# A recommendation tower on one core: a field fetched by SyncE row by row, a ninth table partly gathered, products and layer 1 moved up, the last spread cut into pieces

### What is the reference?

```python
e = jnp.stack([tbl_0[ids[:, 0]], ..., tbl_25[ids[:, 25]]], axis=1)   # (512, 26, 128)
T = jnp.concatenate([dense[:, None, :], e], axis=1)                  # (512, 27, 128)
Z = jnp.einsum('bnd,bmd->bnm', T, T)
z = Z[:, iu0, iu1]                                                   # 351 pairs, i < j
h = jnp.concatenate([z, r_dense], axis=1)                            # (512, 479)
h = jnp.maximum(h @ W_top1 + b_top1, 0.0)                            # 512 wide
h = jnp.maximum(h @ W_top2 + b_top2, 0.0)                            # 256 wide
y = h @ W_top3
```

### Which lines change?

- The ninth table is picked for tiles 1 to 3 only; tile 0's rows of it are gathered by GpSimd. One field of the last tile is no longer gathered by GpSimd: SyncE reads the 128 ids into registers, eight at a time, and issues one DMA for each row, 48 of them among the loads of tables and 80 behind the loads of weights. GpSimd's count stays at 65.
- The order on TensorE: tile 0's products go ahead of the ninth table's matmuls, tile 1's products ahead of layer 1 of tile 0, tile 2's products ahead of layer 1 of tile 1; layer 1 of tile 2 begins before tile 3's products. Layer 1 of each tile sits in two PSUM buffers and its ReLU goes in halves.
- The products of the last tile are signalled in two halves, and the first two quadrants of its spread go in half pieces: six pieces for four.

```diff
@@ -31,14 +31,23 @@
 N1, N2 = 512, 256
 C1 = N1 // P
 
-FIELDS = [list(range(t > 0, NL + 1)) for t in range(NT)]
-SIZES = [[4, 4, 4, 4, 1], [4, 4, 4, 4], [4, 4, 4, 4], [4, 4, 4, 3, 1]]
+SPLIT = 2
+FIELDS = [list(range(SPLIT if t else 0, NL + SPLIT)) for t in range(NT)]
+SIZES = [[4, 4, 4, 4, 2], [4, 4, 4, 4], [4, 4, 4, 4], [4, 4, 4, 3, 1]]
 CHUNKS = [[FIELDS[t][sum(SIZES[t][:c]):sum(SIZES[t][:c + 1])] for c in range(len(SIZES[t]))] for t in range(NT)]
 TC = 4
 
+OWN_FIELD = CHUNKS[NT - 1][3][-1]
+LOADED = 8
+
 
 H = P // 2
 NP = H // 2
...
+
+
+WHOLE = [(q, 0, NP) for q in range(Q)]
+PIECES = [WHOLE] * (NT - 1) + [[(0, 0, NP // 2), (1, 0, NP // 2), (0, NP // 2, NP), (1, NP // 2, NP)] + WHOLE[2:]]
 
...
-
-        pL = [pT[i][:, 0:C1 // 2, :] for i in range(2)]
-        pG = ps("pG", [P, B])
+        pG = ps("pG", [P, C1, P])
+
+        pL = [[b[:, 0:C1 // 2, :] for b in (pT if t == NT - 1 else [pH, pG])] for t in range(NT)]
 
         def upper(words):
 
             return words.bitcast(BF16)[..., 1:2 * D:2]
 
-        def pick(o):
-
-            if o == NH - 1:
-                return pG[:, :]
-            n = B // H
-            return pZ[:, o % 4 * n:(o % 4 + 1) * n, :].rearrange("p a b -> p (a b)")
+        def pick(o, a, b):
+
+
+            if o < NH - SPLIT:
+                n = B // H
+                return pZ[:, o % 4 * n:(o % 4 + 1) * n, :].rearrange("p a b -> p (a b)")[:, a:b]
+            of = pG if o == NH - SPLIT else pH
+            return of[:, a // P:b // P, :].rearrange("p a b -> p (a b)")
 
         ids_in = sem("ids_in")
+        own_ids_in = sem("own_ids_in")
+        own_got = sem("own_got")
         ids_all_in = [sem(f"ids_all_in{o}") for o in range(NH)]
...
+            def fetch(first):
+
+                _, at = nc.values_load_multi_w_load_instructions(
+                    own_idx[:, first:first + LOADED], engines=[mybir.EngineType.SP], min_val=0,
+                    max_val=tables[OWN_FIELD].shape[0] - 1,
+                    skip_runtime_bounds_check_because="ids index this table in the reference")
+                for i in range(LOADED):
+                    p = first + i
+                    sp.dma_start(rows[p:p + 1, NT - 1, OWN_FIELD, :],
+                                 tables[OWN_FIELD][bass.ds(at[i], 1), :]).then_inc(own_got, 16)
+
             sp.dma_start(idx[:, :, :], ids).then_inc(ids_in, 16)
             sp.dma_start(raw[:, 0, 0:HEAD, :], small[0][:, 0:HEAD, :]).then_inc(head_in, 16)
             sp.dma_start(raw[:, 0, HEAD:HR, :], small[0][:, HEAD:HR, :]).then_inc(raw_in[0], 16)
@@ -208,12 +237,20 @@
                 sp.dma_start(raw[:, o % RAW, :, :], small[o]).then_inc(raw_in[o % RAW], 16)
                 if o == 1:
                     sp.dma_start(dnT[:, :], dense).then_inc(dense_in, 16)
+                if o == 2:
+                    sp.dma_start(own_idx[:, :], own_ids).then_inc(own_ids_in, 16)
+                if o == RAW:
+                    sp.wait_ge(own_ids_in, 16)
+                if o >= RAW:
+                    fetch((o - RAW) * LOADED)
             sp.dma_start(take_s[:, :], take).then_inc(take_in, 16)
             sp.dma_start(w1d_s[:, :], w1d).then_inc(w1_in, 16)
             sp.dma_start(w1z_s[:, :, :], w1z).then_inc(w1_in, 16)
             sp.dma_start(w2_s[:, :, :], w2.rearrange("(k p) n -> p k n", p=P)).then_inc(small_in, 16)
             sp.dma_start(b2_s[:, :], b2.broadcast_to([P, N2])).then_inc(small_in, 16)
...
@@ -231,6 +268,8 @@
             for t in range(NT):
                 for c, fields in enumerate(CHUNKS[t]):
                     for f in fields:
+                        if (t, f) == (NT - 1, OWN_FIELD):
+                            continue
                         pool.indirect_dma_start(
                             rows[:, t, f, :], None, tables[f],
                             bass.IndirectOffsetOnAxis(ap=idx[:, t, f:f + 1], axis=0)).then_inc(got[t][c], 16)
...
@@ -240,7 +279,10 @@
             def turn(t, c):
                 n = turn_of(t, c)
 
-                pe.wait_ge(got[t][c], 16 * len(CHUNKS[t][c]))
+                own = t == NT - 1 and OWN_FIELD in CHUNKS[t][c]
+                pe.wait_ge(got[t][c], 16 * (len(CHUNKS[t][c]) - own))
+                if own:
+                    pe.wait_ge(own_got, 16 * P)
                 if n >= 2:
 
                     pe.wait_ge(kept, n - 1)
...
                 for p in range(NP):
                     for c in range(2):
                         v = vec[:, t, c * H + 2 * p:c * H + 2 * p + 2, :]
                         last = pe.matmul(pZ[H * c:H * (c + 1), p, 0:2 * NV].rearrange("m (h n) -> m h n", h=2),
                                          v.rearrange("d h n -> d (h n)"), v[:, :, 0:NV], start=True, stop=True)
-                last.then_inc(dotted, 1)
+                    if p == NP - 1 or (t == NT - 1 and p == NP // 2 - 1):
+                        last.then_inc(dotted, 1)
 
             def sums(t, n):
 
...
-                    return pL[n // 2][:, n % 2, :], n % 2 == 0
-                return pH[:, n, :], n == 0
+                return pL[t][n // (C1 // 2)][:, n % (C1 // 2), :]
 
             def layer1_dense(t):
                 if t == 0:
                     pe.wait_ge(w1_in, 32)
                     pe.wait_ge(dense_in, 16)
...
+            def layer1(t, a=0, b=C1):
+
 
                 if t == 0:
                     pe.wait_ge(ones_done, 1)
-                pe.wait_ge(spread, (t + 1) * Q)
-                for n in range(C1):
+                pe.wait_ge(spread, pieces(t + 1))
+                for n in range(a, b):
                     for j in range(NJ):
-                        last = pe.matmul(sums(t, n)[0], w1z_s[:, j, n * P:(n + 1) * P], zT[:, t, j, :],
+                        last = pe.matmul(sums(t, n), w1z_s[:, j, n * P:(n + 1) * P], zT[:, t, j, :],
                                          start=False, stop=(j == NJ - 1), skip_group_check=True)
-                    if n == C1 - 1 or (t == NT - 1 and n == C1 // 2 - 1):
+                    if n % (C1 // 2) == C1 // 2 - 1:
                         last.then_inc(sum1, 1)
 
             def layer2_bias():
 
-                pe.wait_ge(act1, NT - 1)
+                pe.wait_ge(act1, 2 * (NT - 1))
                 pe.matmul(sums2(NT - 1), ones[:, :], b2_s[0:1, :], start=True, stop=False)
 
             def layer2(t):
                 if t == 0:
                     pe.wait_ge(small_in, 48)
-
-                    pe.wait_ge(pick_kept, NH)
-                elif t < NT - 1:
-
-                    pe.wait_ge(shifted, t)
-                pe.wait_ge(act1, t + 1)
                 for k in range(C1):
-                    if t == NT - 1 and k == C1 // 2:
-
-                        pe.wait_ge(act1, t + 2)
+                    if k % (C1 // 2) == 0:
+
+                        pe.wait_ge(act1, 2 * t + k // (C1 // 2) + 1)
                     last = pe.matmul(sums2(t), h1[:, k, :], w2_s[:, k, :],
                                      start=(k == 0 and t < NT - 1), stop=(k == C1 - 1))
                 last.then_inc(sum2, 1)
...
@@ -354,53 +392,61 @@
 
             for n in range(WARM):
                 pe.matmul(pT[0][:, 0, :], ident[:, :], ident[:, :], start=True, stop=True)
-            for o in range(NH - 1):
+            for o in range(NH - SPLIT):
                 pick_rows(o, 0, B)
                 for t, c in behind(o):
                     turn(t, c)
+            turn(1, 1)
+            turn(1, 2)
             dots(0)
+            pick_rows(NH - 2, P, B)
+            turn(1, 3)
             pick_rows(NH - 1, P, B)
             turn(2, 0)
             turn(2, 1)
+            dots(1)
             layer1_dense(0)
+            layer1(0)
             turn(2, 2)
             turn(2, 3)
-            dots(1)
-            layer1(0)
+            layer2(0)
+            dots(2)
+            layer1_dense(1)
+            layer1(1)
             turn(3, 0)
-            layer2(0)
-            layer1_dense(1)
             turn(3, 1)
-            dots(2)
-            layer1(1)
+            layer2(1)
             turn(3, 2)
-            layer2(1)
             turn(3, 3)
+            layer1_dense(2)
+            layer1(2, 0, 2)
             turn(3, 4)
-            layer1_dense(2)
+            layer1(2, 2, 3)
             dots(3)
-            layer1(2)
+            layer1(2, 3, 4)
             layer1_dense(3)
             layer2(2)
             layer2_bias()
...
             layer1(3)
             layer2(3)
 
-        def product_part(t, q, g, odd):
-
+        def product_part(t, piece, g, odd):
+
+            q, a, b = piece
             r = QP if g == Q - 1 else NR + 6
             c = NV * (q % 2) + 2 * g + odd
-            to = zT[QP * g:QP * g + r, t, :, q * NP:(q + 1) * NP]
-            of = pZ[QP * q:QP * q + r, :, c:c + 2 * Q * (NJ - 1) + 1:2 * Q]
-            mask = take_s[QP * g:QP * g + r, 0:NJ].unsqueeze(2).broadcast_to([r, NJ, NP])
+            to = zT[QP * g:QP * g + r, t, :, q * NP + a:q * NP + b]
...
@@ -435,15 +481,16 @@
```

(168 more changed lines are left out.)

3 lines of the change are left out of this document (1 added, 2 removed).

### What does the profiler show before the change?

One profiled execution on the slowest core, in us unless ns is written; L12 is line 12 of the kernel. 1 busy time (PEld: TensorE's weight loads), 2 busy tenths in 40 slices (PEclk: granted clock), 3 DMA queues, 4 the chain that ended last, 5 costly groups with the idle time before them and its releaser, 6 DMA issues.

```text
span 107.7 us, 2470 instructions
## 1 busy us (share of the span) xinstructions
PE 101.4 (94%) x990; PEld 70.5 (65%) x995; DVE 73.3 (68%) x191; ACT 44.9 (42%) x104; POOL 62.4 (58%) x72
## 2 busy tenths in 40 slices
PE   4999999999999999999997999999899989999991
PEld 4834445454545444546448858899799969998790
DVE  5399999999999999999700089107950696059601
ACT  4450768060606030504223298419721982096020
POOL 2477777777777777777777677777777500000000
PEclk9999999999999999999999999999999999999999
DMA  1879978282828368962211111211212200000000
GB/s 34 263 294 397 379 221 278 75 266 76 270 74 267 98 205 245 382 241 61 65 50 50 55 49 52 70 56 50 55 49 55 56 20 0 6 0 0 6 0 1
DMA packets 6796, 13.12 MB, mean 122 GB/s; under 512 B 1904, under 2 KB 4080, under 8 KB 6784
## 3 DMA queue, kind: packets, MB, share of 16 engines
q1 hardware_dynamic: 4560, 8.56, 23.7%
q0 software_dynamic: 2080, 4.26, 14.0%
q10 hardware_dynamic: 144, 0.13, 0.5%
HBM read 12.95 MB, written 0.00 MB: 120 GB/s over the span
## 4 chain that ended last, share of the span: by engine, by line
POOL 42%; PE 18%; issue 18%; ACT 8%; DMA 6%; DVE 5%; DVEq 0%
POOL rows L234 42%; PE pZ L297 7%; ACT zT L478 6%; PE pG L349 4%; DMA idx<-ids 3%; DVE zT L443 3%; DMA rows<-tbl,idx 3%; PE pT L326 3%; PE pH L316 2%; PE pH L349 2%; PE pT L248 1%; ACT h L506 1%; DVE zT L441 1%; DVE zT L446 1%; ACT vec L478 1%
## 5 line engine op out<-in xcount | busy, mean ns | idle before, releaser
L234 POOL DMA_INDIRECT rows<-tbl,idx x65 | 61.6, 948 | 22.3 <-issue 19.5
L432 DVE TENSOR_SCALAR hot<-ids_all,row_s 128x512 bf16<-128x512 int16 x78 | 25.0, 390 | 1.8 <-DMA ids_all<-ids_small 1.6
L478 ACT ACTIVATE vec<-pZ 128x512 f32<-128x512 f32 (+1 forms) x9 | 11.4, 1272 | 33.0 <-PE pZ L279 33.0
L478 ACT ACTIVATE zT<-pZ 30x96 f32<-30x96 f32 x64 | 15.4, 241 | 15.3 <-PE pZ L297 11.2
L441 DVE COPY_PREDICATED zT<-take_s,pZ 32x96 f32<-32x96 int32 x16 | 4.2, 264 | 24.1 <-ACT zT L478 23.7
L269 PE MATMUL pZ<-hot,raw 128*128 128x512 bf16 x69 | 17.5, 396 | 0.2
L274 PE MATMUL pZ<-hot,rest 128*128 128x512 bf16 x71 | 17.0, 379 | 0.1
L279 PE MATMUL pZ<-hot,low 128*128 128x512 bf16 x71 | 17.0, 379 | 0.1
L297 PE MATMUL pZ<-vec 128*64 128x54 f32 x512 | 15.8, 223 | 0.8 <-ACT vec L478 0.8
L297 PEld LDWEIGHTS pZ<-vec 128*64 128x64 f32 x512 | 15.3, 138 | 1.4 <-issue 1.3
L443 DVE COPY_PREDICATED zT<-take_s,pZ 30x96 f32<-30x96 int32 x48 | 12.5, 260 | 0.9
(11 more groups left out here) (41 smaller groups left out, 55.4 us busy)
## 6 DMA issues: line engine op xcount, KB each, us to landing
raw<-small SPq DMA_DIRECT2D x9, 512.0 KB, 4.5
ids_all<-ids_small SPq DMA_DIRECT2D x9, 128.0 KB, 4.8
rows<-tbl,idx POOLq DMA_INDIRECT x65, 3.1
w1z_s<-w1z SPq DMA_DIRECT2D x1, 768.0 KB, 6.7
w_s<-w SPq DMA_DIRECT2D x1, 512.0 KB, 7.0
raw<-small SPq DMA_DIRECT2D x1, 384.0 KB, 3.8
dnT<-dense SPq DMA_DIRECT2D x1, 256.0 KB, 5.9
w1d_s<-w1d SPq DMA_DIRECT2D x1, 256.0 KB, 5.3
```

The costliest lines, as they stand in the source:

```text
L234: pool.indirect_dma_start(rows[:, t, f, :], None, tables[f], bass.IndirectOffsetOnAxis(ap=idx[:, t, f:f + 1], axis=0)).then_inc(got[t][c], 16)
L432: dve.tensor_scalar(hot[:, n % RING, :], ids_all[:, o, :], row_s[:, k:k + 1], None, ALU.is_equal).then_inc(hot_done, 1)
L478: return act.activation(to, of, ACT.Copy)
```

### How fast was the old version?

| | |
|---|---|
| median of 3 runs | 109.64 us (109.62 to 110.65) |
| the profiled execution: time, span | 109.48 us, 107.7 us |
| granted TensorE clock | 1.00 in the whole span |
| busy in the span | PE 101.4 us (94%), DVE 73.3 (68%), POOL 62.4 (58%), ACT 44.9 (42%) |
| picking a table, 512 columns: 8 matmuls; a table | 1.73 us; 5.2 us |
| picking the tenth, 384 columns: 8 matmuls; a table | 1.30 us; 3.9 us |
| products of tiles 0, 1, 2, 3 begin at | 57.13, 68.2, 79.21, 90.23 us |
| chain that ended last | POOL gathers 42%, PE 18%, issue 18%, ACT 8%, DMA 6%, DVE 5% |

### What was predicted before the run?

GpSimd's gathers were taken to bound the last products' start, near 89.9 us, only 0.3 us earlier; the tail was to gain 0.4. Together 109.64 - 0.3 - 0.4, about 109.0 us, range 108.1 to 112.0.

### What happened to the run time?

New time over old: 1.030, so slower.

| | before | after |
|---|---|---|
| median of 6 runs | 109.63 us (109.21 to 110.65) | 113.28 us (111.86 to 116.28) |
| ratio after / before | | 1.030 (95% interval 1.025 to 1.035): slower |
| profiled execution: time, span | 109.48, 107.7 us | 115.97, 114.2 us |
| granted TensorE clock over the span | 1.00 | 0.955 |
| busy PE / DVE / ACT / POOL | 101.4 / 73.3 / 44.9 / 62.4 us | 103.8 / 74.9 / 45.6 / 63.2 us |

The runs after fall in three groups by TensorE's granted clock: 111.86 and 112.21 us at 1.00, 113.04 and 113.51 at 0.985, 115.97 and 116.28 at 0.955.

What follows compares the result with a forecast made beforehand.

Steps and rivals of the forecast that it cites:

- SyncE in time: SyncE's 128 single-row DMAs: from 38 us, 88 rows and 3.1 us of weight issues remain; no wait up to 0.49 us a row.
- strongest rival: SyncE's row DMAs at 0.55 us each: fourth group 5 us late, kernel about 114 us; slower by over 1% given 0.26.
- The limit of 0.49: SyncE's time a row, in us, above which the last tile's fourth group waits for its rows.
- The gathers' pace: GpSimd's 65 gathers, 1.254 us apart from 4.29 us: the sixty-fourth, for the last tile's fourth group, lands at 86.35 us.
- TensorE's head start: TensorE: tile 2's products begin some 4 us earlier, mostly lost to the gathers; last products near 89.9, only 0.3 us earlier.
- The last spread in pieces: Tail: spread starts 1.95 us earlier, ScalarE saves 0.2, four DVE halves for two wholes add 1.75; net gain 0.4 us.

### Why was the prediction wrong?

The prediction was 109.0 us, a gain of 0.7 us with half of its chances on no change; measured were 113.28 us, 3.0% slower (interval 2.5 to 3.5%), outside its range. The main cause is that SyncE's 128 single-row DMAs end too late: the last row was issued at 88.34 us, and the transposes of the last tile's fourth group, and with them the last products and the whole tail, waited for it until 89.41, though GpSimd's last gather for them had landed at 87.61. With TensorE's clock at 1.00 in all runs, by matmuls that compute nothing new in its idle stretches, the kernel with late rows took 112.31 us and the one with eight rows fetched earlier 110.02 us: 2.3 us.

- **SyncE in time: the step that failed.** The prediction put a row of SyncE at up to 0.49 us before it would hurt, took "in time" for the likeliest case, and named the other case as its strongest rival (0.55 us a row, about 114 us). Measured were 0.51 us a row, of which the issue is only 0.225; and the 80 rows behind the weights started at 47.37 us, where the prediction's own count gives about 45.0, mostly since the weights took 3.9 us to issue and not 3.1, and 0.95 us passed before the first row. The limit of 0.49 also left some 2.1 us for the last row to land; the transposes began 1.1 us behind the last issue. So against that count the 80 rows began 2.4 us later and took 1.8 us longer (41.0 for 39.2), the last one landed 1.1 us sooner, and the fourth group was taken up at 89.41 us, 3.1 us behind the forecast 86.35. That the rival's 114 us lie near the measured 113.28 is partly luck: it had the group 5 us late, and left out the clock. The limit was so near the static issues of 0.33 to 0.43 us, with register loads yet to come on top, that the chance of 0.26 for slower was too small.
- **TensorE's clock: a step that was missing.** The change left TensorE two idle stretches. Before, it was busy for 6.4 of the 6.7 us between the last products and the last layer 1. After, three quarters of a layer 1 had been moved ahead, and it stood idle for 2.1 us there. In the changed kernel's profiled execution the granted clock was 1.00 in the last products and 0.66 in the last layer 1, which took 4.37 us instead of 2.94. With eight of SyncE's rows fetched earlier the kernel took 111.5 us, its last layer 1 4.46 us; the same kernel with two repeats of the dense part in the gap took 110.02 us, its last layer 1 2.94 us. So idle time ahead of the last matmuls cost 1.5 us, in most runs: 17 of the 22 runs of the five kernels that left the gap open stood below 1.00. In the changed kernel itself, two runs at clock 1.00 took 112.0 us on average and two at 0.985 took 113.3. The wait for the rows, 3.2 us, brought another fall, ahead of that one, in its profiled execution: 12 matmuls took 2.77 us at a granted clock of 0.50, where 1.50 is usual at full clock.
- **The gathers' pace: right; their start: wrong.** The prediction had the sixty-fourth gather land at 86.35 us by a pace of 1.25 us from a start at 4.29. The pace held. The start did not: the changed kernel's first gather started at 5.38 us, its second took 1.73 us and not 0.94, and so the sixty-fourth started 1.9 us behind that sum; it landed 2.47 us after its start and not 3.06, which gave 0.6 back. With SyncE's fetch in the program the first gather started at 5.2 to 5.6 us in all six kernels that had it, and at 4.04 where it was taken out, so the sixty-fourth landed at 86.9 us at best and at 87.61 in the changed kernel. This is why the kernel with the rows earlier and the clock held gained nothing (ratio 1.003, interval 0.9996 to 1.0066), where 0.7 us were expected: its fourth group was taken up at 87.78, 1.4 us behind the forecast. Why the ids land later with the fetch is not shown.
- **TensorE's head start, and its loss: right.** Tile 2's products were to begin 4 us earlier, and this to be mostly lost at the gathers. They began at 75.17, not 79.21. TensorE then stood idle ahead of the fourth group: 3.2 us in the changed kernel, and still 0.6 and 1.8 us in the two kernels with the rows fetched earlier, where only the gather was waited for.
- **The last spread in pieces: right.** Predicted were 0.4 us less from the start of the last products to the last layer 1. Before it is 100.76 - 90.23 = 10.53 us; in the kernel with the rows earlier and the tail filled it is 101.47 - 91.27 = 10.20. A half piece's copy took 0.20 us where a whole took 0.26.

The sum, at full clock, from the 109.3 us that the kernel before took beside these runs: -0.7 forecast and +1.4 for the gathers' later start give 110.0, where the kernel with the rows earlier and the tail filled took 110.02. The +2.3 for the late rows, itself the difference of two kernels, gives 112.3, where the changed kernel with its idle stretches filled took 112.31. The clock adds the rest up to 113.28, and more in the runs where it falls twice (116 us).

Two side results bear on the same causes. With SyncE's fetch taken out and GpSimd making all 66 gathers the kernel took 110.98 us, at a clock of 0.984, where the changed kernel's two runs at 0.985 took 113.3: the fetch cost more than the gather that it saved. With the first half of tile 2's layer 1 ahead of the late group, not behind it, the kernel took 111.74 us, and in its one run at clock 1.00 110.39 us, against 112.0 in the changed kernel, with rows as late as ever.

### What carries over to other kernels?

Cost a chain of small DMAs by all that stands between two issues, register loads and addresses too, and multiply by the count: here 0.51 us a row for an issue of 0.225. Count what stands ahead of the chain as well: the 80 rows began 2.4 us later than forecast, and that mattered more than the 0.02 us by which a row passed its limit. Work that can be done early should go into the wait ahead of the late input, not behind it. Before moving matmuls out of a gap that a slower engine sets, look at what TensorE will do in that gap: the time that they filled was free, and leaving it empty cost 1.5 us on the matmuls behind it.

### What did the runs show of the hardware?

- Behind an idle stretch of 2.1 us on TensorE the granted clock fell in most runs of the kernels that had it: in four profiled executions the last layer 1 took 4.4 to 4.6 us instead of 2.94, in a fifth, with 2.15 us idle, it took 2.94 at a clock of 1.00. With under 0.2 us idle there all fourteen runs of two kernels stood at 1.00, though one of them stood idle for 1.8 us ahead of the fourth group in its profiled execution. The same program did both: the changed kernel's six runs stood at 1.00, 0.985 and 0.955, two each.
- With 128 more issues in SyncE's program the load of the ids, the first DMA of all, took 4.1 to 4.5 us to land instead of 3.0 to 3.2, and the second gathers of five of these six kernels took 1.7 to 2.0 us where 0.94 is usual. These profiles count 7 or 8 packets of one instruction queue where the kernels without the fetch count 4 or 5. That the loading of instructions is the reason is only argued.
- For rows of 512 bytes the time to start the DMAs was the bound: 0.51 us a row, some 65 us of SyncE for 64 KB, where the transposes followed the end of the last issue by 1.07 us. The Trainium skill, "DMA: Bandwidth & Descriptors", section "Issuing engines are not separate DMA queues", says that starting DMAs from several engines saves only the sequencer's time to initiate them, which is usually small beside the DMA itself. In this trace it was not small: it took half as long as that 1.07 us for each row.
